# Query and key projections once per pair, stacks filled by SBUF-to-SBUF DMAs

**Profiler page.** One profiled execution on the slowest core, in us unless ns is written; L12 is line 12 of the kernel. 1 busy time (PEld: TensorE's weight loads), 2 busy tenths in 40 slices (PEclk: granted clock), 3 DMA queues, 4 the chain that ended last, 5 costly groups with the idle time before them and its releaser, 6 DMA issues.

```text
span 452.7 us, 7322 instructions
## 1 busy us (share of the span) xinstructions
PE 347.0 (77%) x2055; PEld 271.3 (60%) x2056; DVE 309.1 (68%) x852; ACT 238.7 (53%) x619; POOL 213.0 (47%) x236
## 2 busy tenths in 40 slices
PE   0164787989999998896888744327999999999924
PEld 0153666767767675664655533325888888888812
DVE  3762457877787769878466763863877777778816
ACT  1032158789898687796667633102544444444404
POOL 5121244565575368437624450054466666667320
PEclk9996569989999699998756755555999999999975
DMA  5100000000000000005020335001011111110026
GB/s 136 16 1 0 0 1 1 2 1 1 2 0 1 0 3 25 0 3 162 1 70 2 92 100 179 25 0 35 29 46 39 36 39 39 36 42 20 16 80 200
DMA packets 19437, 16.76 MB, mean 37 GB/s; under 512 B 4778, under 2 KB 16306, under 8 KB 19408
## 3 DMA queue, kind: packets, MB, share of 16 engines
q1 hardware_dynamic: 16912, 12.21, 9.0%
q0 software_dynamic: 2496, 4.21, 3.2%
HBM read 12.66 MB, written 4.65 MB: 38 GB/s over the span
## 4 chain that ended last, share of the span: by engine, by line
PE 55%; DVE 12%; issue 11%; ACT 10%; POOL 6%; DMA 4%; SPq 1%; POOLq 0%; ACTq 0%; DVEq 0%
PE bank L1195 9%; PE bank L1406 8%; PE bank L1197 8%; PE bank L1196 8%; PE bank L1272 6%; ACT p L740 4%; PE bank L1396 4%; PE bank L1306 4%; PE bank L1315 3%; PE bank L1284 2%; DMA pt<-ys_dram 1%; DVE nmax L1013 1%; POOL o_lo L627 1%; PE bank L1343 1%; ACT neg_hi L730 1%
## 5 line engine op out<-in xcount | busy, mean ns | idle before, releaser
L632 POOL TENSOR_TENSOR p<-p,rinv 128x512 f32<-128x512 f32 x64 | 66.4, 1040 | 72.3 <-DVE rinv L1019 72.2
L740 ACT ACTIVATE p<-bank,nmax 128x256 f32<-128x256 f32 x128 | 60.0, 479 | 10.1 <-DVE nmax L1013 8.0
L649 POOL DMA_INDIRECT ys_dram<-diag,out_row x39 | 39.4, 1010 | 37.5 <-PE bank L1360 22.3
L1272 PE MATMUL bank<-ident,p 128*128 128x128 f32 x256 | 47.0, 313 | 7.0 <-ACT pt L750 4.2
L642 POOL DMA_INDIRECT ln<-xs_dram,in_row x39 | 40.0, 1027 | 20.2 <-issue 11.0
L799 ACT ACTIVATE p<-bank 128x512 f32<-128x512 f32 x39 | 23.3, 598 | 49.7 <-PE bank L1197 49.7
L750 ACT COPY pt<-bank 128x512 f32<-128x512 f32 x64 | 37.8, 591 | 16.3 <-PE bank L1272 16.3
L1149 DVE SCALAR_TENSOR_TENSOR p<-p,bank 128x512 f32<-128x512 f32 x39 | 26.8, 687 | 27.9 <-ACT p L799 27.9
L1013 DVE TENSOR_REDUCE nmax<-bank 128x2 f32<-128x512 f32 x64 | 42.9, 670 | 0.8 <-PE bank L1306 0.7
L1272 PEld LDWEIGHTS bank<-ident,p 128*128 128x128 f32 x256 | 32.2, 158 | 18.5 <-ACT pt L750 8.0
L1306 PE MATMUL bank<-wf 64*128 64x256 f32 x128 | 31.9, 349 | 10.8 <-ACT p L740 10.5
(11 more groups left out here) (268 smaller groups left out, 980.1 us busy)
## 6 DMA issues: line engine op xcount, KB each, us to landing
pt<-ys_dram SPq DMA_DIRECT2D x4, 512.0 KB, 5.8
stream<-in_x SPq DMA_DIRECT2D x4, 256.0 KB, 3.4
xs_dram<-w_raw SPq DMA_DIRECT2D x4, 256.0 KB, 2.2
p<-in_L_ffn_W SPq DMA_DIRECT2D x4, 256.0 KB, 4.9
pt<-in_L_ffn_W SPq DMA_DIRECT2D x4, 256.0 KB, 3.8
out<-stream SPq DMA_DIRECT2D x4, 256.0 KB, 2.2
xc<-in_L_ffn_W SPq DMA_DIRECT2D x3, 256.0 KB, 3.0
sq<-in_L_ffn_V SPq DMA_DIRECT2D x3, 256.0 KB, 3.2
```

Source lines behind the costliest of these rows:

```text
L632: g.tensor_tensor(out=p1[:, u % P_BUFS], in0=p1[:, u % P_BUFS], op=ALU.mult, in1=rinv1[:, u, :].unsqueeze(2).to_broadcast([128, KT, HW])). ...
L649: g.indirect_dma_start(ys_dram, bass.IndirectOffsetOnAxis(ap=out_row[:, n:n + 1], axis=0), y_tok[:, n % XBUFS], None, bounds_check=ROWS - ...
L740: a.activation(p1[:, u % P_BUFS, q], sc[:, q], ACT.Exp, bias=nmax1[:, u, q:q + 1], accum_out=sum1[:, u, q:q + 1]).then_inc(l1_exp, 1)
L1272: i = m.transpose(o[:, at:at + 128], p1[:, u % P_BUFS, q, k * 128:(k + 1) * 128], ident[:])
```

**Starting point.**

- timed, median of 3: 454.4 us
- profiled execution, span: 452.7 us
- busy: PE / DVE / ACT / POOL: 347.0 / 309.1 / 238.7 / 213.0 us
- query and key projections of the heads: first, last result (DVE, L1002): 62.9, 202.1 us
- scores (L1306): first, last start: 68.0, 251.0 us
- 64 KB loads / 8 KB loads of `wo_pad`: issue to landing: 2.0 to 3.4 / 1.7 us
- first expert weight load issued by SyncE: 204.4 us
- last loads of expert weights issued: 269.3 to 273.6 us

**Computes.**

```python
def _L1_attn_ref(inputs, Wq, bq, Wk, bk, Wv, bv, Wo, bo):
    # B, S, D = 8, 256, 128; NUM_HEADS = 8, HEAD_DIM = 16
    q = _split_heads(inputs @ Wq + bq, b)
    k = _split_heads(inputs @ Wk + bk, b)
    v = _split_heads(inputs @ Wv + bv, b)
    scores = jnp.einsum('bhqd,bhkd->bhqk', q, k) / jnp.sqrt(16)
    weights = jax.nn.softmax(scores, axis=-1)
    attn = jnp.einsum('bhqk,bhkd->bhqd', weights, v)
    concat = attn.transpose(0, 2, 1, 3).reshape(b, -1, EMBED_DIM)
    return concat @ Wo + bo

def reference(x, ...):
    x = _L0_conv_ref(x, ...)                    # group norm, one-head attention, residual
    t = _to_tokens(x)
    t = t + _L1_attn_ref(_ln_t(t), ...)
    t = t + _L1_ffn_ref(_ln_t(t), ...)          # gate, top 2 of 8 experts
    return _from_tokens(t, x)
```

**Patch.** Queries and keys are projected once per pair with plain weights. ScalarE writes the high part (`qk1_hi`), VectorE the low part (`qk1_lo`). SyncE then copies, for each head, three 16-row parts of the queries and three of the keys into the stack (hi, hi, lo against hi, lo, hi) by DMAs of 16 partitions x 2 KB: 6 per head, 48 per pair, 192 in all. A stack has 48 rows in place of 64. Each head of each parity has a semaphore of its own. The units of a pair go four heads of one image, then the same four heads of the other image, so that both output projections come at the end of a pair. Copies for a pair wait for the scores of the pair two earlier; the stages of SyncE are placed by the scheduler too. The set-up loads each bias once and splits the three weights in two whole operations.

```diff
-STACK = 4
-HT = HEADS * HD * STACK // 128
+SLOTS = 3
+HT = HEADS // 2
@@ stages
-for _s in ["q0", "k0", "q1", "k1", "v", "q2", "k2", "q3", "k3"]:
-    PRE[_s] = (dict(pe=1.3, dve=0.65) if _s == "v" else dict(pe=0.65, act=0.6, dve=0.65), [("bc1", "pool")])
+for _s in ["q", "k", "v"]:
+    PRE[_s] = (dict(pe=1.3, dve=0.65) if _s == "v" else dict(pe=0.65, act=0.7, dve=0.75), [("bc1", "pool")])
...
-    if _k % 2:
-        MIX[f"Wo{_k // 2}"] = (dict(pe=0.65, dve=0.4), [(f"AV{_k}", "dve")])
+    if _k >= PAIR:
+        MIX[f"Wo{_k - PAIR}"] = (dict(pe=0.65, dve=0.4), [(f"AV{_k}", "dve")])
...
+def unit(u):
+    hg, b, j = u // (PAIR * 4), u // 4 % PAIR, u % 4
+    return b, hg * 4 + j
@@ plan
+    for p in range(NP):
+        for h in range(HEADS):
+            after = [("pre", p, "k", "dve")] + [("score", p - 2, f"S{UNITS - 1}", "pe")] * (p >= 2)
+            put("sync", "moves", p, f"M{h}", 2.6 + 2 * (h == 0), after)
@@ SyncE
-                hv = v.rearrange("(t h d) -> h d t", h=2, d=HD)
-                for r in range(2):
-                    for s in range(STACK):
-                        at = (r * STACK + s) * HD
-                        sp.dma_start(bqk[at:at + HD, n, :], hv[r], allow_slow_non_contiguous=True).then_inc(w1_in, 16)
+                sp.dma_start(bqk[:, n:n + 1], v.rearrange("(c a) -> c a", a=1)).then_inc(w1_in, 16)
...
+            def stack(p, h):
+                if h == 0:
+                    sp.wait_ge(l1_qklo, 2 * (p + 1))
+                    if p >= 2:
+                        sp.wait_ge(score_ready, UNITS * (p - 1))
+                t, r = divmod(h, 2)
+                rows = slice(h * HD, (h + 1) * HD)
+                for n in range(2):
+                    for k, part in enumerate((qk1_hi, (qk1_hi, qk1_lo)[n], (qk1_lo, qk1_hi)[n])):
+                        at = 64 * r + HD * k
+                        sp.dma_start(qk_st[p % 2][at:at + HD, n, t].bitcast(f32), part[rows, n].bitcast(f32)).then_inc(stacked[p % 2 * HEADS + h], 16)
@@ ScalarE
-                if s[0] in "qk":
-                    n, t = "qk".index(s[0]), int(s[1:])
-                    if p or t:
-                        act.wait_ge(l1_qk, 2 * HT * p + 2 * t - 1 + n)
-                    ready(s)
-                    a.activation(neg_hi[:, n], bank_of(p, s)[:], ACT.Identity, scale=(mask_q, mask_k)[n][:],
-                                 bias=bqk_masked[:, n, t:t + 1]).then_inc(l1_neg, 1)
+                if s in ("q", "k"):
+                    n = "qk".index(s)
+                    if p:
+                        for h in range(HEADS):
+                            act.wait_ge(stacked[(p - 1) % 2 * HEADS + h], 32 * SLOTS * ((p - 1) // 2 + 1))
+                    ready(s)
+                    a.activation(qk1_hi[:, n], bank_of(p, s)[:], ACT.Identity, bias=bqk[:, n:n + 1]).then_inc(l1_qkhi, 1)
@@ VectorE
-                    v.scalar_tensor_tensor(out=qk_st[p % 2][:, n, t], in0=bank_of(p, s)[:], scalar=bqk[:, n, t:t + 1],
-                                           in1=neg_hi[:, n].bitcast(f32), op0=ALU.add, op1=ALU.add).then_inc(l1_qk, 1)
+                    v.scalar_tensor_tensor(out=qk1_lo[:, n], in0=bank_of(p, s)[:], scalar=bqk[:, n:n + 1],
+                                           in1=qk1_hi[:, n].bitcast(f32), op0=ALU.add, op1=ALU.subtract).then_inc(l1_qklo, 1)
...
+                    if p == NP - 2:    
+                        for h in range(HEADS):
+                            dve.wait_ge(stacked[(NP - 1) % 2 * HEADS + h], 32 * SLOTS * ((NP - 1) // 2 + 1))
@@ TensorE
-                    w = [x_[:, n].rearrange("p h s d -> p (h s d)")[:, t * 128:(t + 1) * 128] for x_ in (wqk_hi, wqk_lo)]
-                    i = mm3(o[:], *w, ln_hi, ln_lo)
+                    i = mm3(o[:], w1_hi[:, n], w1_lo[:, n], ln_hi, ln_lo)
...
-                    b, hd = divmod(int(s[1:]), HEADS)
-                    t, rows = hd // 2, slice(hd % 2 * 64, hd % 2 * 64 + 64)
-                    pe.wait_ge(l1_qk, 2 * HT * p + 2 * t + 2)
+                    b, hd = unit(int(s[1:]))
+                    t, at = hd // 2, hd % 2 * 64
+                    rows = slice(at, at + SLOTS * HD)
+                    if b == 0:
+                        pe.wait_ge(stacked[p % 2 * HEADS + hd], 32 * SLOTS * (p // 2 + 1))
...
-                    b, hg = k // 2, k % 2
+                    hg, b = k // 2, k % 2
...
-                    pe.wait_ge(l1_olo, GROUPS * p + 2 * (b + 1))
+                    pe.wait_ge(l1_olo, GROUPS * p + PAIR + b + 1)
```

More of the change, by code:

```diff
@@ L22 @@
 SCALE1 = HD ** -0.5
-STACK = 4
-HT = HEADS * HD * STACK // 128
+SLOTS = 3
+HT = HEADS // 2
+MOVES = HEADS * 2 * SLOTS
 UNITS = PAIR * HEADS
@@ L51 @@
 PRE = {}
-for _s in ["q0", "k0", "q1", "k1", "v", "q2", "k2", "q3", "k3"]:
-    PRE[_s] = (dict(pe=1.3, dve=0.65) if _s == "v" else dict(pe=0.65, act=0.6, dve=0.65), [("bc1", "pool")])
+for _s in ["q", "k", "v"]:
+    PRE[_s] = (dict(pe=1.3, dve=0.65) if _s == "v" else dict(pe=0.65, act=0.7, dve=0.75), [("bc1", "pool")])
+MOVED = "moved"
 SCORE, TURN, MIX = {}, {}, {}
@@ L95 @@
 LAG_OUT = 6
-PREPARE = 5
-W1_PARTS = 4 * STACK + 3
+PREPARE = 3
+W1_PARTS = 3
 CONSTS = 14
@@ L101 @@
 OWN = 2
-AHEAD = dict(post=-2, weights=-1, prepare=-1, mix=0, turn=0, score=0, pre=1, conv=2)
+AHEAD = dict(moves=0, stores=0, post=-2, weights=-1, prepare=-1, mix=0, turn=0, score=0, pre=1, conv=2)
 def in_order(name):
@@ L146, in plan @@
             if name == "score" and s[0] == "S":
-                last.append(("pre", p, f"k{int(s[1:]) % HEADS // 2}", "dve"))
-            if name == "pre" and s == "q0" and p == 0:
+                last.append(("moves", p, f"M{unit(int(s[1:]))[1]}", "sync"))
+            if name == "pre" and s == "q" and p == 0:
                 last.append(("prepare", 0, f"Z{PREPARE - 1}", "dve"))
             if s in ("rows0", "cols0") and p >= NP - 2:
-                last += [("conv", NP - 1, "proj", "dve"), ("pre", NP - 1, "k3", "dve")]
+                last += [("conv", NP - 1, "proj", "dve"), ("moves", NP - 1, f"M{HEADS - 1}", "sync")]
             if s in ("rows0", "cols0") and p:
@@ L156, in plan @@
                 last.append(("pre", p, "v", "dve"))
-            if name == "pre" and s[0] in "qkv" and p >= 2:
+            if name == "pre" and s == "v" and p >= 2:
                 last += [("score", p - 2, f"S{UNITS - 1}", "pe"), ("mix", p - 2, f"AV{GROUPS - 1}", "pe")]
@@ L172, in plan @@
                     more.append(("mix", (g // 4 - 2) // GROUPS, f"AV{(g // 4 - 2) % GROUPS}", "pe"))
-                if name == "pre" and s[0] in "qk" and engine == "act" and (p or s[1] != "0"):
-                    more.append(("pre", p, f"{s[0]}{int(s[1]) - 1}", "dve") if s[1] != "0" else
-                                ("pre", p - 1, f"{s[0]}{HT - 1}", "dve"))
+                if name == "pre" and s in ("q", "k") and engine == "act" and p:
+                    more.append(("moves", p - 1, f"M{HEADS - 1}", "sync"))
                 if p and (s, engine) in LAST_USE:
@@ L179, in plan @@
                 if p and s == "bc1" and engine == "act":
-                    more.append(("pre", p - 1, "k3", "pe"))
+                    more.append(("pre", p - 1, "v", "pe"))
                 put(engine, name, p, s, length, last + more)
                 last = [(name, p, s, engine)]
+            if s == "xrows" and p < NP - 2:
+                put("sync", "stores", p, s, 0.6, last)
+    for p in range(NP):
+        for h in range(HEADS):
+            after = [("pre", p, "k", "dve")] + [("score", p - 2, f"S{UNITS - 1}", "pe")] * (p >= 2)
+            put("sync", "moves", p, f"M{h}", 2.6 + 2 * (h == 0), after)
     for e in range(EARLY):
         after = [("post", NP - 3, "table", "dve"), ("conv", NP - 1, "bc1", "pool"), ("conv", NP - 1, "proj", "dve")]
-        after += [("weights", NP - 1, f"W{e - 2}", "dve")] * (e >= 2) + [("pre", NP - 1, "k3", "dve")] * (e >= OWN)
+        after += [("weights", NP - 1, f"W{e - 2}", "dve")] * (e >= 2) + [("pre", NP - 1, "v", "dve")] * (e >= OWN)
         after += [("post", NP - 2, "xrows", "act")] * (e > OWN)
@@ L239, in build @@
         iota_e = sb("iota_e", [128, E])
-        mask_q, mask_k = sb("mask_q", [128, 1]), sb("mask_k", [128, 1])
         w0_raw, w1_raw = sb("w0_raw", [C, 4, C]), sb("w1_raw", [C, 3, C])
         w0T_hi, w0T_lo = sb("w0T_hi", [C, 4, C], f32r), sb("w0T_lo", [C, 4, C], f32r)
-        wqk_hi = sb("wqk_hi", [C, 2, HEADS, STACK, HD], f32r)
-        wqk_lo = sb("wqk_lo", [C, 2, HEADS, STACK, HD], f32r)
-        wv_hi, wv_lo = sb("wv_hi", [C, C], f32r), sb("wv_lo", [C, C], f32r)
+        w1_hi, w1_lo = sb("w1_hi", [C, 3, C], f32r), sb("w1_lo", [C, 3, C], f32r)
         wo_pad = sb("wo_pad", [128, 2, C])
@@ L251, in build @@
         bv0_bc, bv1_bc = sb("bv0_bc", [128, C]), sb("bv1_bc", [128, C])
-        bqk = sb("bqk", [128, 2, HT])
-        bqk_masked = sb("bqk_masked", [128, 2, HT])
+        bqk = sb("bqk", [128, 2])
         stats, mv = sb("stats", [C, BATCH, 6]), sb("mv", [C, BATCH, 2])
@@ L290, in build @@
```

(78 more changed lines are left out.)

**Forecast.** The prediction took a pipeline keeping TensorE, VectorE and ScalarE busy from 60 to 202 us as the bound. It summed 454.4 - 13 + 2.5 + 0.5 + 1.5 to about 446 us, range 435 to 456.

**After the run.** New time over old: 1.0392, so slower.

The changed kernel takes 478.8 us (median of 4, 469.9 to 488.7). The forecast was 446 us. Executions over 1.5% above a kernel's fastest count as slow and stay out of the ratios; here they are 481.0 and 488.7 us, and the other two, 469.9 and 476.6 us (middle 473.2), give 3.9% more than the kernel before: ratio 1.0392, 95% interval 1.0306 to 1.0478.

What follows compares the result with a forecast made beforehand.

Steps and rivals of the forecast that it cites:

- The stretch is full on three engines, so work off all three shortens it by 70%: From 60 to 202 us, work removed from TensorE, VectorE and ScalarE: about 70% of some 19 us saved, 13 us.
- A lower granted clock and gaps give back 1.5 us: Pipeline gaps and a lower clock with less TensorE work were to add, say, 1.5 us.
- Both output projections at the end of a pair cost 0.5 us: At the last pair, both output projections now come at its end: some +0.5 us.
- The queue keeps ahead once begun, 2.5 us at the first pair: SyncE's transfers delay only the first pair, first score near 70.5 us against 68.0: +2.5 us.
- Late stacks at each pair give 461 us: In-order queue delivers stacks late for four pairs, 5 us each, about 461 us; chance of slower 0.12.

**Why the prediction was wrong.**

**The main cause.** The work taken off brought no time back, and two things that the forecast priced at 0.5 and 2.5 us cost 9 to 10 us each: the new order of the units (463.8 against 454.4 us when put alone into the kernel before) and the transfers (the changed kernel is some 10 us quicker with all of them left out).

The gain was forecast from work at the full clock, and the clock did not stay. With two thirds of the matmuls of the query and key projections taken out of the kernel before, and nothing else changed, the time stayed at 456.3 against 454.4 us (ratio 1.0005, 0.996 to 1.0049): TensorE had 16.1 us less work (busy time, counted at the full clock) and lost 19.8 us more to the lower clock. In the changed kernel itself, over the attention, work fell by 23.0 us and the loss to the clock rose from 23.2 to 73.0 us in the profiled execution, the slowest of four. That the work taken off brings no time is measured; that the clock took the gain is read from one trace of each kernel. It doesn't hold for every execution: two of the ten with the matmuls taken out had a mean clock of 0.838 and 0.836, where the kernel before has 0.822 to 0.868, and took 453.3 and 457.2 us. What held the time there is open.

**The sum as it stands now.** Work off: 0. New order alone: 463.8 against 454.4 us, +9.4. These two give about 464 us, and the changed kernel with all transfers left out (its stacks hold fixed values, so its scores are not the real ones) took 462.1 and 465.3 us in the two quickest of its four executions. The two quickest of the full change took 469.9 and 476.6 us: some 10 us more. Such executions of one kernel lie up to 7 us apart here, so the 10 us is a rough size. That it comes with the transfers is the difference of these runs; by which way is not settled. Half as many transfers with the same bytes gave nothing back (473.1 us, median), and no kernel was measured that sends them without a score waiting for them.

**"The stretch is full on three engines, so work off all three shortens it by 70%", 13 us: wrong.** This is the step that failed. The counts were right: 24 steps of VectorE and ScalarE gone, 23.0 us of TensorE work less against 19.8. But it took TensorE's speed as all but fixed, with 1.5 us for gaps and clock together. The trace before had a warning: the clock was 0.95 to 1.00 from 100 to 140 us, where the projections lay, and 0.50 to 0.86 in each step of 5 us from 215 to 245 us, where the projections were done and TensorE was busy 3.1 to 5.0 of 5 us. At the full clock a unit (one head of one image) took 2.5 us in the changed kernel against 2.6 before, an estimate of 8 us over 64 units where 13 were forecast; but the changed kernel spent 150 us of the attention at the half clock, at 4.2 us a unit, and the kernel before 38 us. With the matmuls alone taken out it was 80 us, at 4.0 us a unit. ScalarE and VectorE were cut by 16 and 21 us as well, and that too bought nothing: without transfers the changed kernel is no faster than the order alone.

**"A lower granted clock and gaps give back 1.5 us": mis-sized.** It was 49.8 us of clock and 9.3 us of idle time on TensorE in the profiled execution, the slowest of four. The Trainium skill ("TensorE: Matmul & The Clock Gate", section "What's actually happening") says that the default state is throttled and that activity releases it. The direction agrees: with 64 matmuls fewer the loss to the clock rose from 23.2 to 43.0 us. Its table gives the full clock to a busy engine, and here busy time in the records was not enough: in the changed kernel without transfers, from 75 to 95 us, TensorE was busy 20.0 of 20 us and the clock stayed at 0.50, while the kernel before held 1.00 there at 17.2 of 20. What the clock answers to in the mix of matmuls was not tested.

**"Both output projections at the end of a pair cost 0.5 us": mis-sized.** The order of units and projections, put alone into the kernel before, cost 9.4 us (ratio 1.0192, 1.0123 to 1.0261). The prediction priced one projection at the very end and left out that all stages are planned anew around it. TensorE lost 4.1 us more to idle time and 3.1 us more to the clock. Which part of the new order costs the time is open.

**"The queue keeps ahead once begun, 2.5 us at the first pair": the queue keeps ahead, the cost was too small.** An issue takes 0.63 us in place of the 0.46 taken from the small bias loads, so a head takes 3.8 us. The first score began at 71.7 us in place of the 70.5 forecast. TensorE stopped 3.2 us for the second head's stack, and 4.1 us at the last pair, since ScalarE had to wait for the copies to be done with their source. The second stop was not foreseen. With half the transfers the stops that end with one are gone and the kernel still takes 473.1 us, so the pace of the queue is not the main cause. All that the transfers bring is some 10 us (above), and only part of it is seen as stops.

**"Late stacks at each pair give 461 us", the strongest way to the other side: the right side by the wrong mechanism.** This priced the transfers at 20 us against a gain of 13. With no transfers at all the kernel took 468.7 us (median; 462.1 and 465.3 in the two quickest), already slower than before, so there was no gain to be turned and the transfers are some 10 us.

**Ruled out.** Scores over 48 rows in place of 64: 455.7 us, ratio 0.9979 (0.9933 to 1.0026).

**What to carry to other kernels.**

Before work is taken off TensorE, look at the granted clock where that work lies and where it doesn't; if the stretch without it runs at half clock, the saving may come back as slower matmuls. Removing it alone (even with inexact results) is a cheap test. Price a changed order by itself, since a plan around it moves every engine's stages. Split the time of TensorE into idle, work at the full clock and loss to the clock; busy time alone hides this, as it rose here from 347.0 to 373.4 us with 72 matmuls fewer.

**What the runs showed of the hardware.**

- Work taken off TensorE can come back as a lower clock: 16.1 us of projection work less cost 19.8 us of clock in the kernel before (profiled executions), and the time stayed (456.3 against 454.4 us). The other way it did not pay: 20.1 us of work put into the changed kernel made it 487.3 us against 473.2. That these are full matmuls of 128 x 128 x 512 may matter; it wasn't tested.
- At the half clock a record is not twice as long: a 128 x 128 transpose took 0.42 us against 0.27.
- A clock at 0.50 can last although TensorE is busy all the time: 75 to 95 us with 5.00 of 5 us in each step, without transfers. It fell at 71.6 us, after 6 us in which TensorE was busy for 2.0.
- The issue of a copy of 16 partitions x 2 KB from SBUF to SBUF takes 0.59 us, and 0.63 from one start to the next, where the bias loads of 0.2 KB took 0.46; it lands 2.0 us later. One copy with both the queries' and the keys' rows takes the same 0.64 us (24 in 15.39 us) for twice the bytes.
